# Centred weight copies, biases and own-key values through TensorE, and loads on two queues, in a transformer layer with experts

### Which function is being tuned?

```python
# token block
weighted = where(adj & ~eye, rel_dist, 0)
x = concat([atom_embed[ids], (weighted @ neighbor_embed[ids]) * w_rd])
h = x @ w1 + b1
h = (h - mean(h)) * rsqrt(var(h) + eps) * gamma + beta
h = silu(h) @ w2 + b2
# attention: query i sees the odd keys before it, and itself
y = layernorm(h)
q, k, v = y @ W + b
z = softmax(mask(q @ k.T * scale)) @ v
h = h + z @ W_O + b_O
# experts
y = layernorm(h)
probs = softmax(y @ gate_w + gate_b); the two largest, renormalised
h = h + sum(p_e * (silu(y @ w1_e) * (y @ w2_e)) @ w3_e)
```

### What does the change do?

Each layer norm's mean is taken out of the weights once in the prologue: `w2`, `W_O`, `b2`, `b_O` and the embedding table get a centred copy, and the products give a plain and a centred result side by side. The variance is then the mean of the squares of the centred result, which ScalarE squares and VectorE sums. The biases `b2` and `b_O` come in as products of a row of ones. The own key's values, with a column of ones, are weighed before the attention product and added in PSUM by a product with the identity. ScalarE takes over the copy of the transposed weights, the setting of `resid` and the high part of the expert weights; GpSimd clears the diagonal. The constants are loaded by two queues and waited for in parts, and the prologue is reordered. Some expert buffers share memory with earlier ones.

```diff
 # loads: embed and token constants on ScalarE's queue, the rest on SyncE's
+            load_embed(both_embed[:, 0:D], atom_embed)
+            ...
+                load_tok(w2_bd[i * D:(i + 1) * D, i, 0, :], w2)
 # prologue, TensorE
-            pe.wait_ge(consts_loaded, CONSTS)
-            pe.wait_ge(pool_const, PC)
+            table_weights()
+            tok_weighted(0)
+            pe.wait_ge(dve_const, TABLE_AT)
+            tok_embed(0)
+            tok_neighbors(0)
+            turn_qkv()
+            tok_z(0)
+            pe.wait_ge(dve_const, W2_AT)
+            pe.wait_ge(pool_const, PC)
+            tok_w2(0)
+            turn_qkv_back()
+            key_query()
+            att_y(0)
 # attend (TensorE)
+                wait(pe, pv_ready[b // 2], g + 1)
                 for j in range(4):
-                    last = mm(ps_z[:, par, j * w:(j + 1) * w], probs_t[:, par, j, :],
-                              v_odd[:, b, j, :, :], start=(j == 0))
-                last.then_inc(z_done[b], 1)
+                    mm(ps_z[:, par, j * w:(j + 1) * w], probs_t[:, par, j, :], v_odd[:, b, j, :, :], start=(j == 0))
+                mm(ps_z[0:HALF, par, 0:4 * w], ident[0:HALF, 0:HALF],
+                   pv_even[:, b // 2, par * H:(par + 1) * H, :].rearrange("p h d -> p (h d)"),
+                   start=False).then_inc(z_done[b], 1)
 # project_out (TensorE)
                 for par in range(2):
+                    out = ps_z[:, par, 3 * P:4 * P]
+                    mm(out, ones_row[0:33, :].bitcast(F32R), bo_rows[0:33, :, :].rearrange("p i f -> p (i f)").bitcast(F32R),
+                       stop=False)
                     for c in range(2):
-                        last = mm(ps_z[:, 0, 384 + par * D:384 + (par + 1) * D], zt[:, par, c, :], wo_sb[:, c, :],
-                                  start=(par + c == 0))
+                        last = mm(out, zt[:, par, c, :], wo_sb[:, c, :, :].rearrange("p i f -> p (i f)"), start=False)
 # tok_w2 (TensorE)
+                mm(ps_tok[:], ones_row[0:33, :].bitcast(F32R), b2_rows[0:33, :, :].rearrange("p i f -> p (i f)").unsqueeze(1)
+                   .broadcast_to([33, GB, P]).bitcast(F32R), stop=False)
 # denominators and normalize (VectorE)
-                dve.tensor_copy(den_v, z[:, :, :, DH]).then_inc(z_step[p], 1)
-                dve.tensor_tensor(den[0:HALF, :], den[0:HALF, :], p_diag[:, p, :], ALU.add).then_inc(z_step[p], 1)
-                dve.reciprocal(rden[:], den[:]).then_inc(z_step[p], 1)
-                dve.tensor_tensor(pdn[:], p_diag[:, p, :], rden[0:HALF, :], ALU.mult).then_inc(z_step[p], 1)
+                dve.reciprocal(rden[:].rearrange("p (c h) -> p c h", c=2), z_view()[:, :, :, DH]).then_inc(z_step[p], 1)
 ...
-                dve.tensor_tensor(pv_even[:], v_even[:, 2 * p:2 * p + 2, :, :].rearrange("p b h d -> p (b h) d"),
-                                  bc(pdn[:], DH), ALU.mult).then_inc(z_step[p], 1)
-                dve.tensor_tensor(zn[0:HALF, :, :], zn[0:HALF, :, :], pv_even[:], ALU.add).then_inc(zn_ready[p], 1)
 # own_values (VectorE), before gate(g - 1) for p = 0 and behind it for p = 1
+                dve.tensor_tensor(pv_even[:, p, :, :], v_even[:, 2 * p:2 * p + 2, :, :].rearrange("p b h d -> p (b h) d"),
+                                  bc(p_diag[:, p, :], DH + 1), ALU.mult).then_inc(pv_ready[p], 1)
 # statistics: bn_stats x4 and bn_aggr x4 become one square (ScalarE) and one sum (VectorE)
-                for b in range(GB):
-                    ins = dve.bn_stats(st[:, b, :], src(b))
-                for b in range(GB):
-                    ins = dve.bn_aggr(mv[:, b, :], st[:, b, :])
+                act.activation(sq_a[:], ps_tok[:].rearrange("p (b f) -> p b f", b=GB)[:, :, 0:D], ACT.Square)\
+                   .then_inc(a_squares, 1)
+                dve.tensor_reduce(ss_a[:], sq_a[:], AXX, ALU.add).then_inc(a_stats, 1)
 # norm: four tensor_scalar become one tensor_tensor with the broadcast rstd
+                dve.tensor_tensor(z_tok[:], ps_tok[:].rearrange("p (b f) -> p b f", b=GB)[:, :, 0:D], bc(rs_a[:, 1, :], D),
+                                  ALU.mult).then_inc(z_ready, 1)
 # ScalarE's order in a body
+                if there(g, -1):
+                    gate_squares(g - 1)
                 if there(g, 1):
                     tok_nbr(g + 1)
+                    tok_wt(g + 1)
                 if there(g, -1):
-                    rstd(g - 1, mv_c, rs_c, c_stats, c_rstd)
-                if there(g, 1):
-                    rstd(g + 1, mv_a, rs_a, a_stats, a_rstd)
+                    rstd(g - 1, ss_c, rs_c, c_stats, c_rstd)
+                softmax(g, 0)
+                if there(g, 1):
+                    tok_squares(g + 1)
+                    rstd(g + 1, ss_a, rs_a, a_stats, a_rstd)
                 if there(g, -1):
                     gate_y(g - 1)
-                softmax(g, 0)
                 softmax(g, 1)
 # VectorE's order in a body
                 softmax(g, 0)
                 if there(g, -1):
                     gate_norm(g - 1)
-                if there(g, 1):
-                    tok_wt(g + 1)
                 if there(g, -1):
                     gate_split(g - 1)
                 row_maxima(g, 1)
+                softmax(g, 1)
                 if there(g, 1):
                     tok_stats(g + 1)
-                softmax(g, 1)
+                own_values(g, 0)
```

More of the change, by code:

```diff
@@ L242, in lm_tower_kernel @@
                 "s_psum", "max_step", "sub_ready", "dsub_ready", "p_ready", "pd_ready"))
+        pv_ready = [sem(f"pv_ready{p}") for p in range(NP)]
         pt_psum = sem("pt_psum")
@@ L275, in ago, with row, col @@
             return s[(q - d) % 2], i * (QB // 2) + (q - d) // 2 + 1
+        def row(ap):
+            return ap.rearrange("(a n) -> a n", a=1)
+        def col(ap):
+            return ap.rearrange("(n a) -> n a", a=1)
         def bc(ap, n):
@@ L402, in step, with mask, one_hots @@
                 pool.wait_ge(pool_const, n)
-            for t in (w1_bd, w2_bd, gate_bd, wrd_col):
-                pool.memset(t[:], 0.0 if t is not wrd_col else 1.0)
-            step(pool.memset(a_bd[:], 0.0))
+            def mask(g):
+                wait(pool, pair_loaded, (g + 1) * 64)
+                wait(pool, transposed_w, g)
+                passed_by(pool)
+                pool.tensor_copy(adj_f[:], adj_sb[:]).then_inc(adj_ready, 1)
+                pool.wait_ge(adj_ready, g + 1)
+                pool.tensor_tensor(
+                    weighted[:].rearrange("p b (two t) -> p b two t", two=2),
+                    rel_sb[:].rearrange("p b (t two) -> p b two t", two=2),
+                    adj_f[:].rearrange("p b (t two) -> p b two t", two=2), ALU.mult).then_inc(weighed, 1)
+                pool.wait_ge(weighed, g + 1)
+                passed_by(pool)
+                pool.affine_select(out=weighted[:], in_=weighted[:], compare_op=ALU.not_equal, fill=0.0, base=0,
+                                   pattern=[[0, GB], [-1, P]], channel_multiplier=1).then_inc(masked, 1)
+            def one_hots(g):
+                wait(pool, ids_loaded, (g + 1) * 16)
+                wait(pool, nb_psum, g)
+                passed_by(pool)
+                pool.tensor_scalar(
+                    one_hot[:].rearrange("p b (two t) -> p b two t", two=2),
+                    ids_sb[:].rearrange("p b (t two) -> p b two t", two=2),
+                    atom_no[0:NA, :], None, ALU.is_equal).then_inc(onehot_ready, 1)
+            pool.memset(wrd_col[:], 1.0)
+            for t in (w1_bd, w2_bd, gate_bd, b2_raw, bo_raw):
+                last = pool.memset(t[:], 0.0)
+            step(last)
             step(pool.memset(ident[:], 0.0))
@@ L454, in _ @@
                                         fill=float(NE ** u), base=-u, pattern=[[-4, 32]], channel_multiplier=1))
-            pool_steps[0] = n
-            step(pool.memset(pads[:], 0.0))
+            assert n == PC, n
+            for i in range(0, 2 * NE, 4):
+                step(pool.memset(pads[:, i:i + 4, :], 0.0))
             step(pool.iota(pads[:, :, ROW - 1:ROW].bitcast(I32), pattern=[[P, 2 * NE], [0, 1]], base=DUMP,
@@ L591, in _ @@
[L591 to L598, removed]
-            last.then_inc(pe_const, 1)
@@ L600, in _, with table_weights @@
-            a_banks = [ps_scores[:, 0, :], ps_scores[:, 1, :], ps_z[:, 0, :], ps_z[:, 1, :]]
-            for h in range(H):
-                r, c = h % 4, h // 4
-                at = slice(r * DH, (r + 1) * DH)
-                last = mm(a_banks[r][:, c * D:(c + 1) * D],
-                          qkv_t[at, 1, c, :, :].rearrange("p a f -> p (a f)"), qkv_t[at, 0, c, 0, :],
-                          start=(c == 0))
-            last.then_inc(pe_const, 1)
+            def table_weights():
+                pe.wait_ge(embed_loaded, N_EMBED)
+                pe.wait_ge(pool_const, IDENT_AT)
+                pe.transpose(ps_tok[:, 0:NA], both_embed[:], ident[0:NA, 0:NA]).then_inc(pe_const, 1)
```

(165 more changed lines are left out.)

329 lines of the change are left out of this document (134 added, 195 removed).

### What does the profiler show before the change?

The page is one execution under the profiler, slowest core; times in us unless marked ns, Lnnn a source line. Parts: engine busy times, 40 slices in busy tenths (PEclk is TensorE's granted clock), DMA queues, the critical chain, the costliest instruction groups (busy, mean ns, idle before and its releaser), DMA issues.

```text
span 945.9 us, 15752 instructions
## 1 busy us (share of the span) xinstructions
PE 680.6 (72%) x3848; PEld 567.8 (60%) x3849; DVE 505.4 (53%) x1690; ACT 308.1 (33%) x758; POOL 406.7 (43%) x527
## 2 busy tenths in 40 slices
PE   0468887877878878787787878878621798888810
PEld 0347575776857768577585766867521677667700
DVE  0545658677586775867667586775550222222204
ACT  0133433335333353333424333343201333333300
POOL 7011061542615426144261533514152577777770
PEclk9995767758678586675757667586655977998955
DMA  2900010100101001010010101000003333333009
GB/s 50 172 23 24 1 46 1 45 18 27 45 0 45 22 23 45 0 45 22 23 41 4 45 3 42 14 9 23 0 30 96 80 90 88 90 91 83 27 26 268
DMA packets 73057, 43.18 MB, mean 46 GB/s; under 512 B 31242, under 2 KB 66058, under 8 KB 73034
## 3 DMA queue, kind: packets, MB, share of 16 engines
q1 hardware_dynamic: 63178, 29.12, 13.3%
q0 software_dynamic: 8704, 13.26, 4.1%
q10 hardware_dynamic: 1152, 0.53, 0.2%
HBM read 25.41 MB, written 17.47 MB: 45 GB/s over the span
## 4 chain that ended last, share of the span: by engine, by line
PE 50%; DVE 19%; issue 11%; ACT 9%; SPq 4%; POOL 3%; DMA 2%; DVEq 1%; POOLq 0%; ACTq 0%
PE ps_z L581 17%; PE bank L581 15%; PE ps_scores L581 5%; PE bank L733 5%; DVE row_max L1301 4%; PE bank L753 3%; PE bank L658 2%; PE bank L887 2%; PE bank L907 2%; SPq L369 2%; POOL expert_out L569 2%; DVE pv_even L1343 1%; DVE y L1225 1%; ACT v_even L1022 1%; DVE zn L1347 1%
## 5 line engine op out<-in xcount | busy, mean ns | idle before, releaser
L569 POOL DMA_INDIRECT expert_out<-y_rows,ends x144 | 137.9, 958 | 65.8 <-issue 41.5
L528 POOL DMA_INDIRECT sorted_rows<-rows,slot_u x128 | 126.8, 991 | 52.9 <-issue 39.9
L495 POOL COPY picked_before<-picked_all 128x16 bf16<-128x16 bf16 x16 | 3.1, 196 | 264.3 <-DVE picked L1411 264.3
L581 PEld LDWEIGHTS ps_z<-v_odd,probs_t 128*128 128x128 f32 x512 | 113.1, 333 | 0.6 <-issue 0.6
L581 PE MATMUL ps_z<-v_odd,probs_t 128*128 128x66 f32 x512 | 112.7, 415 | 0.5 <-DVE resid L1353 0.5
L733 PE MATMUL bank<-ident,probs 128*128 128x128 f32 x256 | 67.4, 416 | 26.7 <-ACT zt L1041 12.5
L733 PEld LDWEIGHTS bank<-ident,probs 128*128 128x128 f32 x256 | 46.7, 214 | 39.2 <-issue 32.1
L487 POOL TENSOR_TENSOR resid<-h_tok,bo_bc 128x256 f32 (+1 forms) x16 | 11.6, 723 | 115.4 <-DVE h_tok L1260 115.4
L1035 ACT ACTIVATE probs_t<-bank 128x512 f32<-128x512 f32 x64 | 38.0, 594 | 69.8 <-PE bank L733 69.3
L581 PE MATMUL bank<-y_t,a_bd 128*128 128x128 f32 x256 | 55.6, 407 | 0.0
L581 PEld LDWEIGHTS bank<-y_t,a_bd 128*128 128x128 f32 x256 | 53.5, 317 | 0.0
(11 more groups left out here) (227 smaller groups left out, 1596.8 us busy)
## 6 DMA issues: line engine op xcount, KB each, us to landing
x_rows<-sorted_rows SPq DMA_DIRECT2D x144, 65.0 KB, 1.8
rel_sb<-_fside_BSS_rel_dist_dram SPq DMA_DIRECT2D x32, 128.0 KB
ids_sb<-in_x_dram SPq DMA_DIRECT2D x16, 200.0 KB
expert_out<-y_rows,ends POOLq DMA_INDIRECT x144, 2.1
ew<-in_L_ffn_w_dram SPq DMA_DIRECT2D x4, 512.0 KB, 10.4
sorted_rows<-rows,slot_u POOLq DMA_INDIRECT x128
ew<-expert_out SPq DMA_DIRECT2D x4, 512.0 KB
ew_high<-expert_out SPq DMA_DIRECT2D x4, 512.0 KB
```

Source lines behind the costliest of these rows:

```text
L528: pool.indirect_dma_start(sorted_rows, bass.IndirectOffsetOnAxis(ap=slot_u[:, k, b:b + 1], axis=0), rows[:, k, b, :], None).then_inc(rows_ ...
L569: pool.indirect_dma_start(expert_out, bass.IndirectOffsetOnAxis(ap=ends[:, q, u, 1:2].bitcast(U32), axis=0), y_rows[:, q, u, :], None).the ...
L581: return pe.matmul(out, lhsT, rhs, start=start, stop=stop, skip_group_check=True)
```

### How fast was the old version?

| what | before |
|---|---|
| median of 3 runs | 952.84 us |
| profiled execution, own time | 947.69 us |
| its span | 945.9 us |
| granted TensorE clock, mean | 0.736 of full |
| PE busy | 680.6 us (72%) |
| DVE busy | 505.4 us (53%) |
| ACT busy | 308.1 us (33%) |
| POOL busy | 406.7 us (43%) |
| chain of waits: PE, DVE, issue, ACT | 50%, 19%, 11%, 9% |

### Did it help?

Run time went up by 4.2%.

The changed kernel is slower: 995.21 us (985.40 to 1012.18 in 4 runs) against 952.07 us, a ratio of 1.0415 with a 95% interval of 1.0332 to 1.0499.

A forecast was written before the change was run, and what follows sets the result against it. The prediction took TensorE to bound most of a group's time, with short waits. From 953 us, -17 for the prologue, +10 for fifteen groups and -3 for the last group and its gate gave 943 us, range 920 to 968.

The forecast's parts named there:

- -17 for the prologue: Prologue: earlier loads and a token path started on its own bring first scores from 62.22 to near 45 us, -17 us.
- +10 for fifteen groups: Fifteen steady groups: at most +1.25 us each, taken as +0.7 because waits absorb some, or +10 us in all.
- -3 for the last: Last group and its gate: little work there hides the chains that become shorter, so -3 us.
- Four products at about 0.4 us each, +1.6 us a group: TensorE in each group: four added 264-column products, priced from 0.765 us for 512 columns, cost +1.6 us.
- the strongest way to the other side: Groups: added products at the lower clock, nothing absorbed, about 2.4 us each, +36 us, ending near 969 us; slower: 0.31.
- Doubling 64 columns is nearly free, since the weight load bounds: W_O products in each group: doubling wo's 64 columns costs almost nothing, as 66 columns already cost their weight load, 333 ns.
- Bias products, +0.6 us: TensorE in each group: the small added products for the biases cost +0.6 us.
- The shorter chain gives back 1.05 us: Before the first transposed z: den's chain shortens by about 1.9 us, but only TensorE's 1.05 us idle time is gained.
- y_t comes 0.4 us later in ScalarE's order: Group: y_t follows rs_a, whose sum now stands behind the second softmax subtraction, +0.4 us.
- VectorE's order at the front gives 0.3 us back: Front of each group: the changed order of VectorE's operations saves 0.3 us.

### Why was the prediction wrong?

The forecast was 943 us: -17 for the prologue, +10 for fifteen groups, -3 for the last. It was wrong because of one term, that of the groups: they grew by 57 us (39.8 to 43.6 us each), not by 10, while the prologue came out better than forecast.

**The main cause.** The change adds to every group four float32 products of 264 columns by the identity, which bring in the own key's values. They stand on TensorE, the engine on the path, and mostly where its granted clock is 0.5, that is 1.2 GHz. A pair of sequences took 3.31 us at that clock before and takes 5.64 us after, +2.33 us. In the profiled execution all 16 first pairs ran so and 7 of the 16 second pairs (6 in the first 15 groups, and the last): 23 x 2.33 = 54 us, in stages that grew by 60 us in all. Adding these products alone to the kernel before made it 102 us slower, 75 us of it in the longer pairs and a part in a wait for ScalarE that only this combination has. Where the products for w2 and W_O were kept narrow and the biases left out, taking them out (values back on VectorE) brought the kernel from 1000.7 to 960.8 us. Taken out of the changed kernel alone they gave only 10 to 17 us (978.5 us). In that kernel the VectorE operations that came back run beside GpSimd's and take up to 1.9 us a group longer; that this is what hid the rest is likely and not shown.

**The second cause.** The 54 us are not the whole account of the growth. The wider products for w2 and W_O and the bias products added up to 3.5 us a group, and parts of a group moved to the higher clock, which gave some of it back. Without the bias products the changed kernel took 978.1 us. With the own values on VectorE, narrow products without biases took it from 978.5 to 960.8 us. These gains do not add: with the own-key products kept, the same narrowing left the time as it was (1000.7 us).

**Term by term.**

- *Prologue, -17 us.* Right in kind: the first scores moved from 62.22 to 39.03 us, -23.2 us.
- *Four products at about 0.4 us each, +1.6 us a group.* This step failed. The price came from the score products, 0.765 us for one instruction of 512 columns. But a float32 product is two instructions, those instructions overlap (16 of them kept the engine busy for only 5.5 us), and they ran at a granted clock of 1.0 (418 to 422 us). An own-key product measured (5.64 - 3.31) / 2 = 1.17 us at the lower clock, so four are 4.7 us. The lower clock stood in the forecast only as the strongest way to the other side, with 2.4 us a group; the granted clock of 0.5 in both pairs of the kernel before made it the ordinary case.
- *Doubling 64 columns is nearly free, since the weight load bounds.* This step failed too, with a smaller sum. At the lower clock four instructions for W_O went from about 0.8 us with 64 columns to 1.15 with 128, and the four for w2 from 1.15 with 128 columns to about 1.9 with 256, a doubling that the forecast did not name.
- *Bias products, +0.6 us.* Too low. The b2 product alone spans 0.79 us at the lower clock, and one for b_O 0.32 to 0.47 us, four times a group. Without the bias products the kernel took 978.1 us instead of 995.2, about 1.1 us a group by the medians and 0.7 by the ratios.
- *The shorter chain gives back 1.05 us.* The chain did shorten: a reciprocal of 0.26 and a multiply of 0.69 us, done at 455.1 us, where the transposes begin at 458.35. But TensorE still stood idle 0.72 us, now for ScalarE's copy of the transposed probabilities. So it gave back 0.3 us.
- *y_t comes 0.4 us later in ScalarE's order, and VectorE's order at the front gives 0.3 us back.* The first was right; of the second nothing shows. From the group's scores to the first pair it was 13.6 us before (418.06 to 431.67) and 14.1 after (434.28 to 448.38).
- *The last group gains 3 us.* It lost 2.7 us: both of its pairs are 2.3 us longer, which is 4.7 us and outweighs the shorter chains.

The timeline of the changed kernel shows four of these: three lines of TensorE, and VectorE's shorter chain (start us, duration us, and in brackets the idle time before it and what ended it):

```profile
449.91 1.14 PE L575 MATMUL ps_z<-pv_even,ident 64*64 64x264 f32 x2
...
453.94 0.79 PE L575 MATMUL bank<-b_rows,ones_row 33*128 33x512 f32 x1
...
458.35 0.63 PE L764 MATMUL bank<-ident,zn 128*128 128x128 f32 x4 [0.72 <-ACT probs_t L1104]
...
454.12 0.26 DVE L1440 RECIPROCAL rden<-ps_z 128x16 f32<-128x16 f32 x1 [1.21 <-PE ps_z L575]
454.41 0.69 DVE L1449 TENSOR_TENSOR zn<-ps_z,rden 128x512 f32<-128x512 f32 x1
```

**What moved the clock.** In the changed kernel's group that starts at 434.28 us TensorE worked from 447.29 to 457.63 us without a pause, and the granted clock rose to 1.0 at about 457.4 us, the end of that stretch. In 9 of the first 15 groups the second pair ran at 1.0. In 4 it had risen and fallen back, in this group 3.4 us after it rose, and in 2 it had not risen at all, though the stretches (92.46 to 102.8 and 140.14 to 150.5 us) were the same. With the own-value products in bfloat16 the same stretch ran from 279.51 to 288.5 us and the clock did not rise, and neither did it with narrow products for w2 and W_O, where the stretch ended at 469.2 us after about 9 us. Both kernels gave TensorE less to do and were no faster: 1006.8 and 1000.7 us. Yet with the values back on VectorE the clock rose for 3.4 us at 143.4 us, at the end of a stretch of only 8.1 us. So the length of the stretch alone does not decide it. No run changed the clock alone, and the link from the longer unbroken stretch to the rise is not shown. The page "TensorE: Matmul & The Clock Gate" of the Trainium skill, Part 1, says that the throttled state is the default and that activity releases it; a rise at the end of an unbroken stretch agrees with that in direction.

**What stays open.** How much the new order of the other engines costs the changed kernel itself was not measured apart, nor how the loss divides between the own-key products and the wider ones. Its first part of a group is 0.5 us longer (14.1 against 13.6 us), 8 us over 16 groups. And groups with the same instructions took 41.3 or 47.1 us, by the clock that their second half met; why it is 9 to 6 here is not known.

### What carries over to other kernels?

Before moving work from an idle engine to TensorE, look at the granted clock in the very stretch where it will stand, and cost the work by a row of the same kind in that stretch, counting how many instructions make one product. Extra columns were not free here behind a weight load of 128 x 128: at the lower clock one instruction took about 0.21 us with 66 columns, 0.29 with 128 and 0.47 with 256. A product with a 64 x 64 weight and 264 columns took 1.17 us, nearly all of it columns. A chain made shorter on another engine is worth no more than TensorE's idle time before its end, and then only to the next thing that it waits for.

### What did the runs show that was not expected?

- Less TensorE work can leave the time as it was: the four own-value products at 0.42 instead of 1.14 us gave 1006.8 us instead of 995.2. In the profiled execution, the longest of four, both pairs of every group stayed at 1.2 GHz; even the shortest of the four took 995.8 us.
- VectorE's addition of two tiles of 64 x 512 took 0.69 us alone, and 1.77 to 1.80 us while GpSimd ran a mask of 128 x 512, whose own time rose from 1.55 to 1.82 us. The page "GPSIMD Engine Reference" of the Trainium skill, Specifications, says that GpSimd's SBUF interfaces are shared with VectorE, with contention for VectorE instructions that have two SBUF inputs; the addition is one of those, and the trace agrees.
- A wait can keep two engines apart: GpSimd's wait for h_tok held its mask back until VectorE's additions were done, and moving that one operation to ScalarE brought them together. In the kernel with narrow products and the values on VectorE this cost about 2 us a group.
